# A two-layer graph network on one core: one 512-edge piece a step in layer 1, in place of two of 256

## The edit

Layer 1's steps consist of one piece of 512 edges in place of two of 256.

```diff
-PARTS = (2, 2)
+PARTS = (2, 1)
 PIECE = tuple(STEP // h for h in PARTS)
 
 NSTEP = tuple(-(-(NB + (E - NB) // PIECE[k]) // PARTS[k]) for k in range(2))
```

## The computation

```python
s = node_feature[:, :64]; v = node_feature[:, 64:].reshape(N, 32, 3)
s = s @ W_nl0;  v = einsum('nmi,mk->nki', v, W_nl1)         # plus skip_s, skip_v
sh1 = sqrt(3) * edge_attr / norm(edge_attr)
w = relu(edge_feature @ W_fc1) @ W_fc2                       # 224 weights per edge
w0, w1, w2, w3, w4 = split(w, [64, 128, 160, 192])
xs, xv = s[dst], v[dst]                                      # gather
tp = concat([w0 * xs, w3 * dot(xv, sh1) / sqrt(3),
             (w1 * xs) x sh1, w2 * xv, w4 * cross(xv, sh1) / sqrt(2)])
agg = segment_sum(tp, src, N) / 32                           # 480 sums per node
# agg @ W_out + skip, silu and sigmoid gates, residual, layernorm
```

## The kernel as it stood

| what | us |
|---|---|
| time, median of 3 | 3874.01 (3866.84 to 3875.86) |
| span of the profiled execution | 3871.9 |
| TensorE matmuls busy | 2675.6 (69%) |
| VectorE busy | 2540.4 (66%) |
| GpSimd busy | 2754.2 (71%) |
| ScalarE busy | 1429.4 (37%) |

### One profiled run, no edit

One profiled execution on the slowest core, in us unless ns is written; L12 is line 12 of the kernel. 1 busy time (PEld: TensorE's weight loads), 2 busy tenths in 40 slices (PEclk: granted clock), 3 DMA queues, 4 the chain that ended last, 5 costly groups with the idle time before them and its releaser, 6 DMA issues.

```text
span 3871.9 us, 57665 instructions
## 1 busy us (share of the span) xinstructions
PE 2675.6 (69%) x9702; PEld 1480.7 (38%) x9702; DVE 2540.4 (66%) x5675; ACT 1429.4 (37%) x4836; POOL 2754.2 (71%) x2495
## 2 busy tenths in 40 slices
PE   2326555665655556666666667667999999999986
PEld 1223223332323223333333334554444444444446
DVE  7924444444444444566666665216999999999984
ACT  4321111111111111011111111226888888888874
POOL 0317777777777777777777777776777777777760
PEclk9997877777777877788888787557999999999995
DMA  2332222222222222222222224223333333333350
GB/s 76 112 101 59 58 57 60 56 60 56 59 58 57 59 56 61 60 62 61 60 63 60 60 62 51 55 56 79 87 88 89 88 88 88 88 88 88 88 65 21
DMA packets 351967, 265.07 MB, mean 68 GB/s; under 512 B 183431, under 2 KB 313559, under 8 KB 351683
## 3 DMA queue, kind: packets, MB, share of 16 engines
q0 software_dynamic: 118272, 165.35, 19.5%
q1 hardware_dynamic: 226716, 91.94, 10.2%
q10 hardware_dynamic: 6820, 6.40, 0.5%
HBM read 216.79 MB, written 45.79 MB: 68 GB/s over the span
## 4 chain that ended last, share of the span: by engine, by line
POOL 44%; issue 21%; DVE 15%; DMA 5%; DVEq 5%; PE 4%; SPq 3%; ACT 1%; POOLq 1%; ACTq 0%
POOL ordered L520 23%; POOL gath L512 21%; DVE acc L1081 4%; DVEq L1075 3%; DVE msg L1163 3%; DMA msg<-in_edge_attr 2%; PE pa L540 2%; PE pw L540 2%; DVE ta L1158 1%; DVE msg L1161 1%; DMA gath<-table,rows 1%; SPq L412 1%; DVE hot L1155 1%; DVE td L1153 1%; DVE msg L1160 1%
## 5 line engine op out<-in xcount | busy, mean ns | idle before, releaser
L540 PE MATMUL pa<-msg,hot 128*125 128x449 f32 (+1 forms) x3328 | 1745.1, 678 | 867.8 <-DVE msg L1142 800.6
L512 POOL DMA_INDIRECT gath<-table,rows x1664 | 1672.3, 1005 | 588.7 <-issue 488.8
L540 PEld LDWEIGHTS pa<-msg,hot 128*125 128x125 f32 x3328 | 728.0, 230 | 1684.9 <-DVE acc L1081 832.6
L520 POOL DMA_INDIRECT ordered<-gsh x800 | 1034.4, 1293 | 249.8 <-issue 241.1
L794 ACT ACTIVATE gsh<-gath,rows 128x160 f32<-128x160 f32 x2496 | 818.7, 414 | 136.7 <-DVE kl L1121 66.4
L1129 DVE TENSOR_TENSOR tu<-pw,rows 128x384 f32<-128x384 f32 x208 | 116.0, 558 | 895.2 <-DMA gath<-table,rows 882.4
L1081 DVE TENSOR_TENSOR acc<-acc,pa 125x449 f32 (+1 forms) x832 | 534.3, 642 | 18.3 <-PE pa L540 18.2
L746 ACT COPY gsh<-gsh 125x256 f32<-125x256 f32 x200 | 80.8, 404 | 1098.9 <-DMA gsh<-place 1096.4
L540 PE MATMUL pw<-fc,hT 64*128 64x192 f32 (+1 forms) x3328 | 431.2, 358 | 0.0
L540 PEld LDWEIGHTS pw<-fc,hT 64*128 64x128 f32 x3328 | 296.5, 187 | 70.8 <-DVE msg L1163 63.9
L774 ACT COPY efT<-pz 64x128 f32<-64x128 f32 x208 | 53.4, 257 | 694.7 <-PE pz L608 694.6
(11 more groups left out here) (183 smaller groups left out, 2638.3 us busy)
## 6 DMA issues: line engine op xcount, KB each, us to landing
rows<-ordered SPq DMA_DIRECT2D x416, 70.0 KB, 1.9
gath<-table,rows POOLq DMA_INDIRECT x1664
gsh<-in_edge_attr SPq DMA_DIRECT2D x200, 125.0 KB
ordered<-gsh POOLq DMA_INDIRECT x800, 3.0
rows<-ordered SPq DMA_DIRECT2D x416, 22.0 KB
ordered<-msg SPq DMA_DIRECT2D x80, 107.4 KB
msg<-in_edge_attr SPq DMA_DIRECT2D x20, 312.5 KB
gsh<-meta SPq DMA_DIRECT2D x200, 11.7 KB
```

What stands on the lines that cost most here:

```text
L512: pool.indirect_dma_start(gath[:, u % SL, t * F:(t + 1) * F], None, table[k], bass.IndirectOffsetOnAxis(ap=i_ap, axis=0)).then_inc(gathere ...
L520: pool.indirect_dma_start(ordered[1][0:E, :], bass.IndirectOffsetOnAxis(ap=inplace[:, v, c:c + 1], axis=0), row1[:, v, c, :], None).then_i ...
L540: return nc.tensor.matmul(o, l, r, start=start, stop=stop)
```

## A guess before measuring

With VectorE relieved, TensorE or GpSimd was to bound layer 1's loop: 208 x 5.33 = 1109 us before, 220 x 5.17 = 1137 us after, 28 us more. Forecast 3900 us, 8 times in 10 between 3876 and 3932 us.

## On the chip

Run time went up by 0.89%.

| | before | after |
|---|---|---|
| time, median of 5 (us) | 3874.83 (3866.84 to 3885.37) | 3912.33 (3893.50 to 3914.83) |
| span of the profiled execution (us) | 3871.9 | 3913.0 |
| layer 1's loop, first to last `td` (us) | 2655.30 to 3773.89 = 1118.6 | 2652.33 to 3815.46 = 1163.1 |
| steps in it | 208 | 220 |

The change makes the kernel slower: ratio 1.0089, 95% interval 1.0066 to 1.0112, 37.5 us between the medians. The forecast was 3900 us, with 3876 to 3932 us as the range.

What follows compares the result with a forecast made beforehand.

Steps and rivals of the forecast that it cites:

- VectorE sets the pace, and the change takes it off the limit: Layer 1's loop: VectorE, busy all the time, sets the 5.33 us step; after the change it stops being the limit.
- VectorE's step falls by an addition and a kl, 0.90 us, to about 4.4 us: Layer 1's step: the change takes one addition (0.66 us) and one kl (0.24 us) from VectorE, leaving about 4.4 us.
- The next limit is TensorE or GpSimd, and the step comes to 5.17 us: Layer 1's step after: TensorE gives 5.08 us, GpSimd 5.11 to 5.35 us; 5.17 us was taken.
- GpSimd may keep its old 5.35 us a step: Slower case for layer 1's loop: GpSimd's step stays 5.35 us, so 220 steps take 1177 us, 68 us more.
- long now and then: GpSimd in layer 1: besides a 1.81 us gather each eight steps, others are drawn out occasionally, making the mean 1.032 us.
- VectorE's pace: GpSimd's drawn-out gathers in layer 1: part of their time is VectorE's pace in another guise, part probably GpSimd's own.
- The engines other than VectorE do their full step 12 times more, because the blocks' last pieces leave more room empty: Layer 1's loop: steps go from 208 to 220, 5.8% more, each a full step for every engine but VectorE.
- the sum is +28 us: Layer 1's loop: 208 x 5.33 = 1109 us before, 220 x 5.17 = 1137 us after, 28 us more.
- the 40 us that the forecast had allowed for GpSimd's step: Layer 1's loop: 68 us more if GpSimd keeps 5.35 us a step, against 28 us more at 5.17 us.

## Looking back

### Why the prediction came out right, and what it missed

The main cause of the outcome: the change adds empty steps, and they are dear. The larger piece raises the fixed number of steps from 208 to 220, while the steps that hold edges go only from 201 to 202. The 18 empty steps after take 128.9 us in the trace, the 7 before 48.2 us, 80.7 us more; the full steps give back 36.2 us. With the number of steps set back to 208 and the larger piece kept, the kernel took 3838.07 us, ratio 0.9889 to the kernel before, in place of 3912.33 us.

- VectorE sets the pace, and the change takes it off the limit: right. VectorE was busy 200.00 of 200 us before and 184.21 after, when it waits 0.40 us a step for ScalarE's scaled rows, and the full step fell from 5.352 to 5.145 us. GpSimd had no gap before either beyond its 0.30 us (309.5 + 91.4 us in 400), but its 66 gathers of over 1.03 us all ended 0.36 to 0.37 or 0.56 to 0.61 us after the start of one and the same instruction of VectorE's step (line 1161), so that it ran tied to VectorE.
- VectorE's step falls by an addition and a kl, 0.90 us, to about 4.4 us: too much. At 184.21 of 200 us and 5.128 us a step (400 us for 78 steps), VectorE is occupied for 4.72 us a step, 0.6 us less than before. Its instructions overlap at their ends in the profile (their durations add up to about 5.6 us a step after), so a duration is more than what an instruction takes of a step. It did no harm to the sum, since VectorE isn't the limit at either figure.
- The next limit is TensorE or GpSimd, and the step comes to 5.17 us: right in size; the trace shows 5.145 us. The 5.17 us was chosen between 5.08 and 5.35 us and not worked out, so that it came so near is in part luck. Of the two engines it was GpSimd. With a quarter of TensorE's sums of products left out, the step stayed at 5.125 us and TensorE's waits grew by what was saved; with one of GpSimd's four gathers left out it fell to 5.028 us, where TensorE was busy for 200.00 of 200 us.
- GpSimd may keep its old 5.35 us a step: it didn't. Four gathers at 1.25 us make 5.0 us, and only the drawn-out ones come on top; the mean of all gathers went from 1.032 to 0.982 us. They are not long now and then, as the forecast had it: between 3100 and 3500 us the second gather of a step took over 1.1 us in 63 of 75 steps before, and in 33 of 78 after. So part of what they had cost was VectorE's pace, as the forecast supposed, and the rest is tied to VectorE too: in the kernel after, 48 of the 50 gathers of over 1.03 us ended 0.01 to 0.05 us after that instruction of line 1161 had started, however early they had begun. The Trainium skill's "DMA: Bandwidth & Descriptors" (section "SWDGE vs HWDGE vs iDMA") says that GpSimd writes its descriptors to rings in the on-chip memory and that VectorE locks it out of there while it runs in its two-port mode. That would draw out a gather, and gathers that end in step with VectorE agree with it; no run here tells such a lock from another tie.
- The engines other than VectorE do their full step 12 times more, because the blocks' last pieces leave more room empty: this is the step that failed. Only one of the 12 added steps holds edges. All of them were priced at 5.17 us, as if they held edges. The empty steps took 7.16 us each. The profile before had it to read: its own last 7 steps took 6.88 us, and between 3720 and 3760 us the DMA engines were busy for 0.87 of the time at 54 GB/s, against 0.36 and 89 GB/s between 3500 and 3600 us. At 5.17 us the sum is +28 us; with the measured step lengths the loop is 44.5 us longer, and the medians differ by 37.5 us.
- Why an empty step is dear: all of its 512 rows of padding name node 0. With padding that names 128 different nodes and nothing else changed, the 18 steps took 5.16 us each and the kernel 3885.07 us; in the kernel before, the same padding took 7 steps from 6.88 to 5.35 us each and the kernel to 3861.64 us. With it in both, the change still costs 21.2 us in the loop: 18 empty steps in place of 7 take 55.5 us more, and the full ones give back 34.3 us.

The range held because the missed term, about 2 us for each of 11 more empty steps, is smaller than the 40 us that the forecast had allowed for GpSimd's step (68 us more at 5.35 us a step, 28 us at 5.17 us). That was no foresight of the empty steps.

### What to carry to other kernels

Where a loop has a fixed number of steps for the worst split of the data, a larger piece moves the bound as well as the filling: count the empty steps before and after, and read their length from the end of the loop, not from its middle. Let padding name different rows, not one. And when a change relieves the engine at 100%, look at how far behind the next ones stand: here 0.6 us was taken from VectorE, and GpSimd, at four gathers of 1.25 us and 0.13 us more for the drawn-out ones, let only 0.2 us of it through. The Trainium skill's "DMA: Bandwidth & Descriptors" (section "Issuing engine by pattern") gives indirect transfers to GpSimd. Fewer gathers lower such a floor: with one of the four left out, the full step fell from 5.145 to 5.028 us.

### What the runs showed of the hardware

- Gathers of which every row reads the same 640 bytes are slow: four of them a step, 128 rows each, held an empty step at 7.16 us, which is 1.79 us a gather as an estimate (with three of them a step, the step took 5.10 us, so at most 1.70 each), with the DMA engines busy for 0.89 of the time at 65 GB/s. Spread over 128 nodes (each read four times a step) the same gathers cost nothing that shows: 5.16 us a step, 0.32 busy, 87 GB/s.
- GpSimd's issue of a gather of 128 rows is steady at 0.95 us and 0.30 us idle, but the second one of a step is often drawn out, by up to about 0.4 us, and in the kernel before once in eight steps to 1.81 us. A drawn-out gather ends at a fixed place of VectorE's step: in the kernel after, 48 of 50 ended within 0.05 us after the start of one instruction, while VectorE's own instructions up to there kept their pace (1.96 to 2.02 us). By what means VectorE holds GpSimd stays open.
